# Passing a barrier before, not after, eight fetches that the next stage reads

### What is the reference?

```python
x = x + _L0_conv_ref(_gn(x), ...)   # two-level wavelet, 1x1 mixes on the coarse bands, back; dense; gelu
x = x + _L1_conv_ref(_gn(x), ...)   # 16 x 16 Fourier modes mixed over channels
x = x + _L2_conv_ref(_gn(x), ...)   # nearest of 512 codes for each pixel
x = x + _L3_conv_ref(_gn(x), ...)   # 3x3 convolution and bias
```

### What was edited?

SyncE no longer issues the eight fetches as the last step of `halves_of`, ahead of the barrier `(b, 0)`. It issues them as the first step of `image`, behind that barrier and ahead of barrier `(b, 1)`. The waits inside `band_fetch` stay as they are, and no other engine's program is touched.

```diff
@@ -365,14 +365,13 @@
                     for u in range(2):
                         sp.wait_ge(s_out[u], 16 + 256 * (b + 1))
                         past(sp)
-                if a is not None:
-                    for i in range(8):
-                        band_fetch(a, i)
 
             halves_of(0, None)
             barrier(sp, 0, 0)
 
             def image(b, last):
+                for i in range(8):
+                    band_fetch(b, i)
                 barrier(sp, b, 1)
```

### Where does the old version spend its time?

The page is one execution under the profiler, slowest core; times in us unless marked ns, Lnnn a source line. Parts: engine busy times, 40 slices in busy tenths (PEclk is TensorE's granted clock), DMA queues, the critical chain, the costliest instruction groups (busy, mean ns, idle before and its releaser), DMA issues. The chain is left out here.

```text
span 8623.2 us, 211553 instructions
## 1 busy us (share of the span) xinstructions
PE 7776.6 (90%) x65872; PEld 4094.3 (47%) x65872; DVE 6929.5 (80%) x15691; ACT 5597.9 (65%) x9384; POOL 2952.3 (34%) x2708
## 2 busy tenths in 40 slices
PE   3789998899988998889988999899998999988999
PEld 2553355434554345643456334563355633555334
DVE  4679877798777987789767997679976799777984
ACT  2559736597365963769536795368944689345982
POOL 2314333143331433324323243233432234332430
PEclk7889999899998999999998999989999899999999
DMA  6200161001610026000351004410043100530002
GB/s 173 67 31 2 29 156 57 26 2 48 157 42 22 2 66 161 24 18 2 84 142 40 2 2 104 122 40 2 2 121 105 41 2 2 138 93 36 1 4 77
DMA packets 1055302, 483.30 MB, mean 56 GB/s; under 512 B 754816, under 2 KB 1020256, under 8 KB 1044064
## 3 DMA queue, kind: packets, MB, share of 16 engines
q1 hardware_dynamic: 1054304, 470.86, 19.8%
HBM read 295.36 MB, written 175.37 MB: 55 GB/s over the span
## 5 line engine op out<-in xcount | busy, mean ns | idle before, releaser
L725 PE MATMUL PS<-score_hi,R 64*128 64x512 f16 x8192 | 1576.4, 383 | 3.0 <-DVE negsharp L1371 2.8
L986 ACT ACTIVATE SCR<-SCR,negsharp 128x512 fp8e4<-128x512 f32 x2048 | 1330.2, 711 | 0.0
L1371 DVE CUSTOM_DVE_ANT_0 R<-PS,SCR 128x512 f32<-128x512 f32 x2048 | 1323.9, 686 | 7.3 <-PE PS L725 6.2
L986 ACT ACTIVATE SCR<-R,negsharp 128x512 fp8e4<-128x512 f32 x2048 | 1329.3, 711 | 0.1
L1371 DVE CUSTOM_DVE_ANT_0 SCR<-PS,SCR 128x512 f32<-128x512 f32 x2048 | 1324.4, 685 | 3.8 <-PE PS L725 3.2
L1503 POOL TENSOR_TENSOR R<-X,tiny 128x1024 f16<-128x1024 f32 x240 | 454.6, 1894 | 2168.2 <-PE PS L725 2168.2
L852 ACT ACTIVATE R<-PS 128x512 f32<-128x512 f32 x512 | 305.7, 597 | 1224.8 <-PE PS L487 1224.6
L453 PE MATMUL PS<-R,conv_hi 128*128 128x512 f16 x3072 | 1017.2, 385 | 48.4 <-POOL R L1456 48.4
L1051 DVE BATCH_NORM_STATS2 bnst<-X 128x6 f32<-128x512 f32 x1536 | 1001.3, 685 | 45.1 <-ACT X L820 37.6
L755 PE MATMUL PS<-R,code_hi 128*64 128x512 fp8e4 x4096 | 827.2, 400 | 11.6 <-DVE X L1378 11.1
L725 PEld LDWEIGHTS PS<-score_hi,R 64*128 64x128 f16 x8192 | 397.5, 94 | 865.6 <-DVE negsharp L1371 434.2
(11 more groups left out here) (186 smaller groups left out, 16058.4 us busy)
## 6 DMA issues: line engine op xcount, KB each, us to landing
SCR<-x SPq DMA_DIRECT2D x512, 256.0 KB, 3.1
out<-R SPq DMA_DIRECT2D x256, 512.0 KB, 3.2
R<-mode_halves SPq DMA_DIRECT2D x48, 1024.0 KB, 4.8
SCR<-x SPq DMA_DIRECT2D x512, 64.0 KB, 2.7
row_bands<-SCR SPq DMA_DIRECT2D x120, 256.0 KB, 2.5
R<-row_bands SPq DMA_DIRECT2D x48, 512.0 KB, 7.4
SCR<-x SPq DMA_DIRECT2D x512, 32.0 KB, 2.5
SCR<-mode_halves SPq DMA_DIRECT2D x16, 1024.0 KB, 5.9
```

Source lines behind the costliest of these rows:

```text
L725: t = pe.matmul(bank(2 * (k % 3) + q), left[c % 2][rows, pix], table[rows, :], start=i == 0, stop=i == 2)
L986: act.activation(OH[k % 3][t2].bitcast(F8), sharp[(2 * k + t2) % 16], ACT.Exp, bias=negsharp[:, k % 8, t2:t2 + 1], scale=-1.0, saturate=Fa ...
L1371: dve.tensor_tensor_reduce(sharp[(2 * k + t2) % 16], bank(2 * (k % 3) + t2), code_bias, -SHARP, FAR, ALU.add, ALU.min, negsharp[:, k % 8, ...
```

### How long did it take before?

| | before |
|---|---|
| median time | 8625.41 us |
| profiled execution | 8625.06 us |
| its span | 8623.2 us |
| TensorE busy | 7776.6 us (90%) |
| VectorE busy | 6929.5 us (80%) |
| ScalarE busy | 5597.9 us (65%) |
| GpSimd busy | 2952.3 us (34%) |
| DMA, whole span | 483.30 MB, mean 56 GB/s |

### What did the forecast say?

SyncE's fetch issues ahead of the barrier, with all engines idle, and the slow jump were taken to be on the path; 4.5 + 3.7 - 3.5 = 4.7 us, six times, 28 us, gave 8598 us, range 8578 to 8626.

### Faster or slower?

The kernel needs nearly the same time, 0.16% less.

Both kernels were run 20 times. The kernel before took 8626.52 us (median; 8619.57 to 8645.08), the kernel after 8617.89 us (8602.01 to 8628.8). The ratio, which is taken over all runs and not from the two medians (these lie 8.6 us apart), is 0.9984, with a 95% interval of 0.9978 to 0.9990: 13.8 us less on 8626.52, between 8.6 and 19.0. The profiled execution of the kernel after took 8615.9 us.

What follows compares the result with a forecast made beforehand.

Steps and rivals of the forecast that it cites:

- the less likely case: Whole kernel: time within 0.2% of before, chance 0.27, against 0.66 for faster and 0.07 for slower.
- its issues: Barrier behind the joint stage: SyncE arrives last; taking its fetch issues off the barrier gains about 4.5 us per jump back.
- The slow jump: Jump back to the loop's top: code fetched through busy DMA engines costs 6.7 us, shrinking to some 3 with quiet ones.
- The other reading: Jump back: the 6.7 us don't depend on load; about 1 us left per jump, 8619 us; no separate chance given.
- Piece 0's landing: After the barrier: landing of piece 0 adds 3.5 us ahead of TensorE's first transposes; VectorE's 1.89 us aggregation hides beside it.
- the sum: At each jump back: 4.5 + 3.7 - 3.5 = 4.7 us gained, six times, 28 us.
- The places without a jump: After the prologue and before image 7: 4.0 us gained against 3.5 plus SyncE's first issue, about zero.
- The route to a slower kernel: After the jump: remaining code queues behind 4 MB of bands (12 us), statistics begin some 2 us later, six times, 8637 us.

Runs made afterwards that it cites:

- run 20: Not a follow-up's label but a count: the kernels before and after were each run 20 times, medians 8626.52 and 8617.89 us.

### Why the gain was half of the forecast

The kernel got faster, by 13.8 us (8.6 to 19.0) where 28 us were forecast. The cause of the gain: all engines had waited for SyncE to issue eight fetches ahead of the barrier, 4.6 us, and then jumped back through DMA engines full of those fetches. The main cause of its being half the forecast: the fetch that the next stage needs first (piece 0 of the eight) now stands behind SyncE's own jump, and comes 1.9 us later than the other engines' restart. In the forecast's chances this is the less likely case: 0.66 for faster, 0.27 for within 0.2%, and measured were 0.16%. Point by point, per jump back, with times as means over the six jumps unless said otherwise, and with "first mix" for TensorE's first matmul that needs both the bands and the statistics:

- SyncE arrived last at the barrier, and its issues were said to be worth 4.5 us. Right: they ended 4.57 us behind VectorE's last step on average, and in the kernel after the barrier opens at VectorE's arrival. After the prologue, where nothing jumps, VectorE's idle time fell from 4.41 to 0.40 us.
- The slow jump was read as code being loaded through busy DMA engines. Right as to the load: with the old order and a wait for all pieces to land before the barrier, TensorE's branch took 3.6 us instead of 6.4 us. The other reading, that the load has no part, was priced at 8619 us, and the measured median is 8617.89 us: the time alone would have spoken for the wrong reading. The size was guessed too large, 3.7 us where TensorE's branch gave 2.8 us. VectorE's restart came 7.43 us earlier (11.94 to 4.51), against 8.2 us forecast.
- Piece 0's landing was added with 3.5 us. Right: it took 3.5 us at the first jump, and 3.56 us passed on average from its issue to the first transposes.
- **The step that failed** is the sum's silence on SyncE: it had the first fetch go out as soon as the engines restart. SyncE too jumps back, and stood again 5 instructions into the loop, for 2.5 us at the first jump (1.7 to 3.0 over the six). Its first issue came 6.42 us behind VectorE's last step, 1.91 us behind VectorE's restart. With 32 more instructions ahead of the loop in SyncE's program, and nothing else changed, this wait was gone (4.43 us, against VectorE's 4.52 us), and the kernel took 0.9977 of the time of before in place of 0.9984, with intervals that overlap.
- The sum then reads: 7.43 us earlier, less 3.56 for the landing, less 1.91 for SyncE, less 0.24 since TensorE had restarted before VectorE: 1.72 us at the first transposes. Another 0.7 us came back up to the first mix, 2.43 us in all, where 4.7 us were forecast. Of it, 0.5 us lie ahead of the statistics' first matmul (2.24 us behind the first transposes before, 1.74 us after): it had waited for VectorE's aggregation, 1.89 us, which now runs while piece 0 is on its way. Which step gave the other 0.2 us was not tried.
- The places without a jump were forecast at about zero. They gave 0.26 us after the prologue and 1.39 us ahead of image 7. Of the 16.2 us that the timelines add up to, 10.3 us are the terms of the forecast as measured, with SyncE's wait and the 0.24 us put in; the other 5.9 us (4.2 and 1.65) stood in no term of it, so that the total came even as near as half is in part luck.
- The route to a slower kernel, that the code behind the first stretch would queue behind 4 MB of bands and delay the statistics, did not happen on the compute engines: the statistics' first matmul came 11.7 us behind VectorE's last step, against 13.9 us before, and from there to the first mix passed 4.57 us, against 4.77 us before. With all eight pieces issued ahead of the jump it was 5.07 us; why was not tried.

Moving piece 0 alone to between the barrier and the jump, with pieces 1 to 7 left behind the jump, gave 0.9945 of the time before, 47 us less. Landing and late issue of this one DMA had held the kernel after back by 4.85 us at each jump.

### What carries over to other kernels?

Let the engine that only issues DMAs pass the barrier first, but try issuing what the next stage reads first between the barrier and a jump back, not at the top of the loop, where the issuing engine's own branch and code load come ahead of it: here that was 47 us against 14 us. Bulk traffic that had begun 5.5 us ahead of the jump lengthened it from 3.6 to 6.4 us; the same traffic issued 0.2 us behind it left the median at 3.6 us. To price such a change, measure the distance from the last work ahead of the barrier to the first place where all inputs meet, at every such barrier, and not to the first engine's restart.

### What did the runs show of the hardware?

- The jump back over the loop of images took 3.4 to 3.9 us on TensorE with quiet DMA engines, and 6.4 us (median; 6.0 to 6.8) when 4 MB of fetches had begun 5.5 us earlier. The taken branches of a short loop took 0.2 to 0.26 us, and the exit of the loop of images 0.078 us. The Trainium skill, page "Advanced Engine Details and Errata", section "Control Flow Timing", has about 108 ns for a compare-and-branch; none of these is that, and the measurement decides.
- The same 4 MB, its first fetch issued 0.2 us behind TensorE's branch, left that at 3.6 us (median; one of six took 4.5 us). SyncE, which jumped behind all eight fetches, stood 5.0 to 6.4 us.
- Where SyncE stands just behind its jump depends on the place in its program: the pause moved from behind the fifth to behind the first instruction when the loop began 4 instructions later, and was gone at 32. The 32 instructions do no work.
- Piece 0 landed in 3.4 to 3.5 us where it was issued at the top of the loop into quiet DMA engines, in 4.2 to 5.0 us where it was issued during the other engines' jumps, and in 3.9 to 4.1 us where it was issued just as they restarted. Why was not tried.
